# Two heads' attention scores, each in its own 64-row half of the PE array, issued alternately

## The edit

A head's products for both passes now contract over the 64 rows (63 in the maximum pass) of its own half, so `qx` is half as large, each half has its own row for the maximum (`PEAK_ROW` is 63, placed by two DMAs), and the mask of a diagonal block is added by two products over 64 rows (`add_masks`), both in the half of the head that it belongs to. The maximum pass of head k and the exponential pass of head k + 1 always lie in opposite halves. Their products of equal width are issued in turn (`both_early`, `both_late`), into different PSUM banks; for this the maximum pass takes its pieces in the order 512, 384, 2 x 256 columns. The halves of the mask and the identity are loaded and cast by eight GpSimd DMAs at the start, in place of one load and two ScalarE casts. Where only one of the passes runs (the first group of heads, and the last batch's second group), products aren't paired but masks are still two products.

```diff
--- before.py
+++ after.py
@@ -61,7 +61,7 @@
 HPT = P // HD
 UH = HPT // 2
 ALIBI_ROW = 3 * HD
-PEAK_ROW = P - 1
+PEAK_ROW = P // 2 - 1
 
 
 def rows_of(f):
@@ -89,8 +89,8 @@
 
         wqkv = [keep(f"wqkv{s}", [P, KD, 3 * D], F32R) for s in ("hi", "lo")]
         bqk = keep("bqk", [P, 4], F32)
-        mask_b = keep("mask_b", [P, 2, P], BF16)
-        ident_b = keep("ident_b", [P, P], BF16)
+        mask_b = keep("mask_b", [P, 2, 2, P], BF16)
+        ident_b = keep("ident_b", [P, 2, P], BF16)
         psum = whole.enter_context(nc.psum_tensor("psum", [P, 8, 512], F32))
         normal = nc.dram_tensor("normal", (T, D), F32).ap()
         mixed = nc.dram_tensor("mixed", (T * TOPK + NB * P, D), F32).ap()
@@ -234,9 +234,9 @@
 
         if first:
             wqkv, bqk, mask_b, ident_b, wqkv_in, bqk_in, maskq_in = attn
-            mask = sb("mask", [P, 2, P], F32)
             apart = sb("apart", [P, P], F32)
             attn_loaded = sem("attn_loaded")
+            masks_loaded = sem("masks_loaded")
             attn_scaled = sem("attn_scaled")
             attn_hi = sem("attn_hi")
             attn_lo = sem("attn_lo")
@@ -395,7 +395,6 @@
                     load_piece(n, w_loaded[n % RING])
                 if first:
                     sp.dma_start(bqk[:, :], bqk_in).then_inc(attn_loaded, 16)
-                    sp.dma_start(mask[:, :, :], maskq_in).then_inc(attn_loaded, 16)
                     for k, n in enumerate(QKV):
                         sp.wait_ge(wlo_done, split_upto[n - RING])
                         sp.dma_start(raw[:, n % RING, :], wqkv_in[k * P:(k + 1) * P, :]).then_inc(attn_loaded, 16)
@@ -403,6 +402,8 @@
                     sp.wait_ge(attn_lo, 2)
                     for n in range(RING):
                         load_piece(n, w_loaded[n])
+                if first:
+                    sp.wait_ge(masks_loaded, 8 * 16)
                 for i in range(RING):
                     sp.wait_ge(put_back[i], 16 * len(range(i, NB, RING)))
                 for c in range(NCH):
@@ -467,6 +468,12 @@
                     pool.wait_ge(made, MADE)
                     nc.gpsimd.tensor_scalar(const("below"), const("below"), 0.0, None, ALU.is_gt).then_inc(made, 1)
                     nc.gpsimd.tensor_scalar(tri_b[:, 0, :], apart[:, :], 0.0, None, ALU.is_gt).then_inc(made, 1)
+                if first:
+                    for t in range(2):
+                        for h in range(2):
+                            own, source = slice(t * P // 2, (t + 1) * P // 2), slice(h * P // 2, (h + 1) * P // 2)
+                            pool.dma_start(ident_b[own, h, :], ident_in[source, :]).then_inc(masks_loaded, 16)
+                            pool.dma_start(mask_b[own, h, :, :], maskq_in[source, :, :]).then_inc(masks_loaded, 16)
                 for n in range(3):
                     split_piece(n)
                 for n in range(N3):
@@ -574,14 +581,11 @@
                     if j >= 1:
                         save_block(j - 1)
                     if first and j == 4:
-                        act.wait_ge(attn_loaded, 4 * 16)
+                        act.wait_ge(attn_loaded, 3 * 16)
                         for k, n in enumerate(QKV):
                             nc.scalar.mul(raw[:, n % RING, 0:D], raw[:, n % RING, 0:D], HD ** -0.5).then_inc(attn_scaled, 1)
                     if first and j == 6:
                         nc.scalar.mul(bqk[:, 0:2], bqk[:, 0:2], HD ** -0.5).then_inc(attn_scaled, 1)
-                        nc.scalar.activation(mask_b[:, :, :], mask[:, :, :], ACT.Copy)
-                    if first and j == 8:
-                        nc.scalar.activation(ident_b[:, :], ident[:, :], ACT.Copy)
                     if first and j in (10, 12):
                         act.wait_ge(attn_scaled, 3)
                         k = j // 2 - 5
@@ -1020,7 +1024,7 @@
 
 
         kx = [sb(f"kx{u}", [P, UH, S], F32R) for u in range(2)]
-        qx = [sb(f"qx{u}", [P, 2 * UH, S], F32R) for u in range(2)]
+        qx = [sb(f"qx{u}", [P, UH, S], F32R) for u in range(2)]
         vx = sb("vx", [P, TT, H, 2 * HD], F32)
         peak = sb("peak", [P, P], F32)
         neg_peak = sb("neg_peak", [2 * UH * TT, P], F32R)
@@ -1095,14 +1099,15 @@
             return psum[:, BANK_M + n % 2 if is_first(b) else BANK_CTX, :]
 
 
-        PIECES = (((0, 0), (1, 256)), ((2, 0),), ((3, 0),))
+        PIECES = (((3, 0),), ((2, 0),), ((0, 0), (1, 256)))
         SMALL = (2 + TT) * 16
         ALL = range(len(PIECES))
         UP = 2 * UH * len(PIECES)
         PARTS = ((0, 1, 0), (0, 0, 1))
         EXTEND = 2 * 2 * 16
         STORED = 3 * 4 * 16
-        PLACED = 16
+        PLACED = 2 * 16
+        half_of = lambda t: slice((P // 2) * t, (P // 2) * (t + 1))
         U2 = 2 * UH
 
         def head(u, k):
@@ -1144,14 +1149,14 @@
                     feats = slice(UH * HD * u, UH * HD * (u + 1))
                     for t in range(2):
                         rows = slice((P // 2) * t, (P // 2) * t + ALIBI_ROW)
-                        for dst, n in ((kx[u][rows], 2 + t), (qx[u][rows, t * UH:(t + 1) * UH], t)):
+                        for dst, n in ((kx[u][rows], 2 + t), (qx[u][rows], t)):
                             sp.dma_start(dst.bitcast(F32), extended_qk[n, feats].rearrange("(h d) g c -> (d g) h c", d=HD))\
                                 .then_inc(extended[u], 16)
 
                 store(0)
                 sp.wait_ge(split_stored, STORED)
                 for u in range(2):
-                    sp.wait_ge(aug_loaded[u], 5 * 16)
+                    sp.wait_ge(aug_loaded[u], 6 * 16)
                     extend(u)
 
                 def body(b, ahead):
@@ -1179,11 +1184,12 @@
                     pool.memset(qx[u][:, :, :].bitcast(F32), 0.0).then_inc(zeroed, 1)
                     pool.wait_ge(zeroed, 2 * u + 2)
                     own = slice(u * UH, (u + 1) * UH)
-                    pool.dma_start(kx[u][PEAK_ROW:, :, :], aug_in[0][2:3, own, :]).then_inc(aug_loaded[u], 16)
                     for t in range(2):
+                        peak_row = slice((P // 2) * t + PEAK_ROW, (P // 2) * t + PEAK_ROW + 1)
+                        pool.dma_start(kx[u][peak_row, :, :], aug_in[0][2:3, own, :]).then_inc(aug_loaded[u], 16)
                         rows = slice((P // 2) * t + ALIBI_ROW, (P // 2) * t + ALIBI_ROW + 2)
                         pool.dma_start(kx[u][rows, :, :], aug_in[t][0:2, own, :]).then_inc(aug_loaded[u], 16)
-                        pool.dma_start(qx[u][rows, t * UH:(t + 1) * UH, :], aug_in[t][2:4, own, :]).then_inc(aug_loaded[u], 16)
+                        pool.dma_start(qx[u][rows, :, :], aug_in[t][2:4, own, :]).then_inc(aug_loaded[u], 16)
                 pool.wait_ge(small_loaded, SMALL)
 
                 def add_bias(b):
@@ -1217,8 +1223,10 @@
 
                 def place(u, n):
                     act.wait_ge(neg_done, n)
-                    act.dma_start(qx[u][PEAK_ROW:, :, :].bitcast(F32).rearrange("p h (i c) -> p (h i) c", c=P),
-                                 neg_peak[:, :].bitcast(F32)).then_inc(peak_placed, 16)
+                    for t in range(2):
+                        peak_row = slice((P // 2) * t + PEAK_ROW, (P // 2) * t + PEAK_ROW + 1)
+                        act.dma_start(qx[u][peak_row, :, :].bitcast(F32).rearrange("p h (i c) -> p (h i) c", c=P),
+                                      neg_peak[t * UH * TT:(t + 1) * UH * TT, :].bitcast(F32)).then_inc(peak_placed, 16)
 
                 def exps(b, s):
                     pr = probs[:, s % (2 * HG), :]
@@ -1292,61 +1300,120 @@
                                  [(wqkv[0][:, k, 2 * D:3 * D], wqkv[1][:, k, 2 * D:3 * D]) for k in range(KD)],
                                  True, True).then_inc(v_done, 1)
 
-                def max_scores(u, q, k, pieces):
+                def wait_ring(u, q, m):
+
+                    ring = banks_m(u, q)
+                    if m >= len(ring):
+                        pe.wait_ge(piece_max, q * UP + m + 1 - len(ring))
+                    return ring[m % len(ring)]
+
+                def max_score(u, k, bank, i, col):
 
                     t, j, _ = head(u, k)
-                    for n in pieces:
-                        piece, m = PIECES[n], len(PIECES) * k + n
-                        ring = banks_m(u, q)
-                        if m >= len(ring):
-                            pe.wait_ge(piece_max, q * UP + m + 1 - len(ring))
-                        bank = ring[m % len(ring)]
-                        for i, col in piece:
-                            keys = max(256, (i + 1) * P)
-                            pe.matmul(psum[:, bank, col:col + keys], qx[u][0:PEAK_ROW, t * UH + j, i * P:(i + 1) * P],
-                                      kx[u][0:PEAK_ROW, j, 0:keys], start=col == 0, stop=False, skip_group_check=True)
-                        for i, col in piece:
-                            last = pe.matmul(psum[:, bank, col + i * P:col + (i + 1) * P], ident_b[:, :], mask_b[:, 0, :],
```

(143 more changed lines are left out.)

## The computation

```python
# B=4, S=512, D=256, 16 heads of 16 features
qkv = x @ Wqkv.T + b_qkv                    # x is normalised before
scores = einsum('bqhd,bkhd->bhqk', q, k) * scale
scores = scores + alibi_bias(16, S)[None, :, None, :]
scores = where(causal, scores, -1e9)
p = softmax(scores, axis=-1)
ctx = einsum('bhqk,bkhd->bqhd', p, v).reshape(B, S, D)
return ctx @ Wout.T + b_out
```

## The kernel as it stood

| | us |
|---|---|
| time, median of 3 (lowest to highest) | 799.88 (799.62 to 800.41) |
| profiled execution, its own time | 796.52 |
| its span | 794.7 |
| TensorE matmul (PE) busy | 617.1 (78%) |
| TensorE weight load (PEld) busy | 494.5 (62%) |
| VectorE (DVE) busy | 420.7 (53%) |
| ScalarE (ACT) busy | 293.4 (37%) |
| GpSimd (POOL) busy | 271.1 (34%) |
| PE busy in the stretch 330 to 360, of 30 | 28.23 |
| DVE busy in the same stretch | 18.46 |
| ACT busy in the same stretch | 12.94 |
| granted TensorE clock in the same stretch | 0.97 |

### Its profile

The page is one execution under the profiler, slowest core; times in us unless marked ns, Lnnn a source line. Parts: engine busy times, 40 slices in busy tenths (PEclk is TensorE's granted clock), DMA queues, the critical chain, the costliest instruction groups (busy, mean ns, idle before and its releaser), DMA issues. The chain is left out here.

```text
span 794.7 us, 12422 instructions
## 1 busy us (share of the span) xinstructions
PE 617.1 (78%) x4106; PEld 494.5 (62%) x4106; DVE 420.7 (53%) x1016; ACT 293.4 (37%) x691; POOL 271.1 (34%) x253
## 2 busy tenths in 40 slices
PE   4799689999406379799879979998579978999840
PEld 3598579888305256467556736655459866998730
DVE  6734934544284566555744627451673394444426
ACT  3426125545201025334442525246233512555520
POOL 3447257777309200100000000000244635777730
PEclk9879879999858589999989988999677898999985
DMA  7324013343436904451615260500132301333346
GB/s 239 91 72 137 1 47 107 113 160 106 140 133 210 152 12 160 81 81 40 178 21 80 80 160 14 68 2 1 36 109 63 100 1 47 107 101 101 107 144 232
DMA packets 50597, 76.18 MB, mean 96 GB/s; under 512 B 6528, under 2 KB 28896, under 8 KB 50528
## 3 DMA queue, kind: packets, MB, share of 16 engines
q1 hardware_dynamic: 42352, 54.74, 26.5%
q0 software_dynamic: 7808, 20.61, 8.4%
q10 hardware_dynamic: 384, 0.13, 0.1%
HBM read 46.23 MB, written 29.10 MB: 95 GB/s over the span
## 5 line engine op out<-in xcount | busy, mean ns | idle before, releaser
L1491 DVE TENSOR_REDUCE peak<-psum 128x1 f32<-128x128 f32 (+3 forms) x256 | 112.4, 484 | 86.3 <-PE psum L1309 81.7
L1306 PE MATMUL psum<-kx,qx 127*128 127x256 f32 (+2 forms) x256 | 89.9, 411 | 17.5 <-DMA qx<-extended_qk 16.4
L1228 ACT ACTIVATE probs<-psum 128x896 f32<-128x896 f32 x64 | 58.7, 918 | 52.5 <-PE psum L1333 52.4
L1330 PE MATMUL psum<-qx,kx 128*128 128x512 f32 (+1 forms) x128 | 45.1, 436 | 22.3 <-DMA qx<-neg_peak 18.8
L430 POOL TENSOR_TENSOR b_wglo<-raw,b_wghi 128x704 fp32r<-128x704 f32 x1 | 1.7, 1681 | 173.1 <-ACT b_wghi L493 173.1
L1306 PEld LDWEIGHTS psum<-kx,qx 127*128 127x128 f32 x256 | 47.3, 206 | 20.2 <-issue 16.6
L1191 POOL TENSOR_TENSOR x<-x,bo 128x1024 f32<-128x1024 f32 (+1 forms) x4 | 9.4, 2341 | 131.8 <-DVE xt L162 131.8
L1309 PE MATMUL psum<-mask_b,ident_b 128*128 128x128 bf16 x256 | 49.8, 237 | 0.0
L450 POOL DMA_INDIRECT mixed<-a_xt,a_put x39 | 38.9, 998 | 13.9 <-issue 8.5
L450 POOL DMA_INDIRECT mixed<-b_xt,b_put x39 | 38.5, 988 | 13.9 <-issue 9.8
L444 POOL DMA_INDIRECT a_xt<-normal,a_take x39 | 37.9, 972 | 14.1 <-issue 10.3
(11 more groups left out here) (328 smaller groups left out, 1916.7 us busy)
## 6 DMA issues: line engine op xcount, KB each, us to landing
extended_qk<-qkhi SPq DMA_DIRECT2D x32, 256.0 KB, 2.3
kx<-extended_qk SPq DMA_DIRECT2D x16, 384.0 KB, 9.0
qx<-extended_qk SPq DMA_DIRECT2D x16, 384.0 KB, 10.5
extended_qk<-qklo SPq DMA_DIRECT2D x16, 256.0 KB, 2.0
raw<-in_wg SPq DMA_DIRECT2D x16, 176.0 KB, 2.4
raw<-in_wu SPq DMA_DIRECT2D x16, 176.0 KB, 2.6
raw<-in_wd SPq DMA_DIRECT2D x16, 176.0 KB
x<-in_x SPq DMA_DIRECT2D x4, 512.0 KB, 6.4
```

The source lines that it names most:

```text
L1228: nc.scalar.activation(pr[:, off[0]:off[2]], psum[:, BANK_EARLY[s % 2]:BANK_EARLY[s % 2] + 2, :] .rearrange("p a c -> p (a c)")[:, 0:off[2 ...
L1306: pe.matmul(psum[:, bank, col:col + keys], qx[u][0:PEAK_ROW, t * UH + j, i * P:(i + 1) * P], kx[u][0:PEAK_ROW, j, 0:keys], start=col == 0, ...
L1330: pe.matmul(psum[:, bank + i, 0:S - i * P], keys(i), queries(i), start=True, stop=False, skip_group_check=True)
L1491: last = nc.vector.reduce_max(peak[:, at:at + 1], psum[:, ring[m % len(ring)], col:col + (i + 1) * P], AX_X)
```

## Measured

New time over old: 1.0151, so slower.

The changed kernel takes 812.75 us (808.35 to 816.16, 4 runs), the kernel before 800.14 us in the same comparison. The ratio is 1.0151, with a 95% interval of 1.0088 to 1.0214: slower, by 12 to 13 us, clear of noise, though whether by more than 2% is open. The forecast was 786 us. The four times lie in two pairs, 808.35 and 809.87, 815.64 and 816.16, so a difference from their median is uncertain by some 5 us.

The account below looks back on a forecast made before the run. TensorE was taken to pace the score steps, with VectorE binding after the change. Over 49 paired steps, 7 us from 28 and another 7 us from the others made about 14 us, giving 786 us, range 773 to 806.

Parts of the forecast that it names:

- products in opposite halves overlap: Paired score steps: TensorE's columns fall from 3,840 to 2,432 a step, so 2.10 us becomes an estimated 1.3 to 1.5 us.
- The other side named beforehand: Halves do not overlap or weight loads block: eight more masks cost 0.4 us a step, about 822 us; slower given 0.21.
- VectorE then binds: Paired steps: VectorE's 1.78 us plus bank hand-overs, some 1.85 us; 28 steps with nothing else running gain 0.25 us each, 7 us.
- steps with projections gain 0.35 us each: Paired steps with the next batch's projections between: PE binds harder, VectorE has evictions too; 0.35 us each, another 7 us.
- the stretches with one pass alone stay as they are: First group's maximum pass: masks double, but VectorE sets that stretch; no time was added for it.
- the contexts stay: Context products after the score steps: forecast to stay as before, as were both feed-forward parts.
- The eight GpSimd loads at the start: Start of the kernel: the loads fall into a wait of GpSimd's, with no time added.
- Placing the maxima by two transfers: Placing of maxima in the attention: forecast to stay as before.

## Looking back

### Why the prediction missed

**The main cause, stated outright.** The change made the kernel slower, 812.75 us against 800.14, for two reasons that have nothing to do with whether the halves overlap. First, where only one pass runs, its 64-row products leave TensorE at 1.2 GHz: with added products of no use in the idle half, the kernel took 803.24 us. Second, the new order of the maximum pass's pieces put a longer piece ahead of the VectorE instruction that frees the projections' only bank: with that instruction moved ahead of the piece, and nothing else changed, it took 800.43 us. With both it took 791.75 us, so the two account for more than the whole loss, and it is then 1% faster than the kernel before.

**That products in opposite halves overlap: right.** Two 512-column products, one in each half, started within 0.01 us of each other, their weight loads at the same 420.50 us, and eight masks took 0.21 us. The Trainium skill, TensorEngine Tiling (Array Packing), section Tiling Modes, says that tiles execute weight loads and matmuls in parallel; this trace agrees. The other side named beforehand, that the halves would not overlap and eight more masks would cost 0.4 us a step and bring 822 us, landed nearer the time for a reason that was false.

**That VectorE then binds: right in three stretches of four, with a term mis-sized.** A clean step, one with no projection in it, was put at 1.85 us, from one reduction of 0.69 us and three of 1.09 us together. Those durations overlap: back to back, 26 reductions took 10.17 us, 1.56 us a step, and a step took 1.60 us instead of 2.10. So the 21 clean steps of the u = 0 stretches were worth 0.5 us each rather than 0.25, and these three stretches got 10.4 us shorter. The other 7 clean steps, in the last batch's u = 1 stretch with its two banks for the maximum pass, went only from 2.24 to 2.05 us, with TensorE and VectorE each waiting 0.2 us for the other, and that stretch gained 0.7 us.

**That steps with projections gain 0.35 us each: wrong.** They lost 0.5 us (3.81 to 4.31). The prediction counted TensorE's work and not the ring of waits: projection, its two evictions, next projection. The reordered pieces stood in the diff. The reduction pair ahead of the lower half's eviction became three, 0.62 to 1.22 us, and TensorE, with time to spare, could only wait. These stretches lost 12.4 us. With the eviction moved ahead of the longer piece a step took 3.70 us, and they got 11.0 us shorter (5.7, 2.7 and 2.6): some 7.7 us by the order, and 3.3 us because the clock rose earlier in the first of them, which the moved instruction did not cause.

**That the stretches with one pass alone stay as they are: wrong, and the largest omission.** The sum held no term for the clock. In the first maximum pass the granted clock went from 0.77 to 0.50 and a head took 2.04 us, so TensorE was the bound and not VectorE; in the last exponential pass a head took 1.91 instead of 1.33 us, and the contexts behind it 7.11 instead of 4.51 us. Together 10.7 us. The prediction had the doubled masks of the first pass hidden behind VectorE; at the slow clock they were not. The kernel before with that first pass alone cut to half height, and as many instructions and columns, stayed at the slow rate for the whole pass, where at full height it sped up after 4.8 us; so it is not the number of masks that kept the clock at 0.50 there. That kernel took 799.24 us, no more than before: in that first pass the slow clock costs only together with the doubled masks, at 2.04 us a head instead of 1.59. The Trainium skill, TensorE: Matmul & The Clock Gate, section What's actually happening, says that activity releases a clock that is throttled by default. The traces agree, and show that a product in one half of the rows, though PE is busy 17.15 of 19 us with it, did not release it here.

**That the contexts stay: wrong.** Besides the last ones, the contexts behind the four u = 1 stretches took 6.78, 6.20, 7.18 and 5.72 us, and 4.51, 4.51, 5.99 and 4.51 us before. The first of these, before and then after:

```profile
318.50 4.51 PE L1359 MATMUL psum<-probs,vx 128*32 128x512 f32 x64
```

```profile
329.08 6.78 PE L1426 MATMUL psum<-probs,vx 128*32 128x512 f32 x64
```

The last head's maximum pass runs alone ahead of them too, and neither edit covered it. Three of the four fall partly into a wait for the transfer of the maxima (5.08 us before, 3.71 us after, at the first), so the price is not known.

**Little terms.** The eight GpSimd loads at the start did fit into its wait (first score product at 272.13 instead of 271.87), as forecast. Placing the maxima by two transfers instead of one was put at nothing; from the first negation to the next product it took 2.89 instead of 2.59 us.

**What stays open.** With the products added in the idle half, two u = 0 stretches were 1.4 and 1.5 us longer (29.97 and 30.17 instead of 28.60 and 28.67). In the first, a 512-column product still took 0.77 us 6.7 us after the stretch's first product, where the changed kernel was at full rate after 4.4 us. As in the first u = 1 stretch, what sets the moment at which the clock rises is not known. Moving the eviction in the kernel before was not tried, so how much of the 8 us it would have had by itself is not known.

### What to carry to other kernels

Splitting the array by rows pays where both halves have work at once; list the stretches in which only one has, and price them at half clock, with whatever full-height work follows. When a change reorders instructions on an engine with time to spare, follow each single buffer round its loop of waits: an instruction that frees it is worth moving, however idle the engine looks. For an engine in a back-to-back run, take the pitch of its instructions, not their durations.

### What the hardware showed that was not expected

- The same number of instructions and columns at 63 or 64 rows kept TensorE at 1.2 GHz for the 11.3 us of a pass, where 127 or 128 rows were at 2.4 GHz after 4.8 us. Adding equal products in the other half, 193 instead of 97 matmuls in 19 us, brought the granted clock from 0.50 to 0.77.
- Adding them also made the kernel 9.5 us faster: TensorE's added work paid for itself.
- The clock can rise at different times after the same products: two kernels that issued the same ones at the same distances for the first 7.4 us of the first stretch of paired products were at full rate 7.7 and 16.3 us into it.
